# Opening two projection blocks in halves of the contraction, and staging halo V evictions in buffers of their own

## The diff under test

TensorE opens with the first half of the contraction of block 1, whose weights now arrive in pieces with the first half of the activations. ScalarE spills these eight partial sums as f32 into KV space that is not yet used. Then all of block 0 runs (its first half with two 1 MB weight loads, its second half with the second half of the activations in pieces), then the second half of block 1; VectorE adds the spilled half to each bank before its eviction. The sixteen halo V evictions go to sixteen staging buffers in KV (the part that holds own K later) and no longer wait for earlier staging buffers; VectorE starts the rotations of own K and Q only after all halo transposes.

```diff
--- before.py
+++ after.py
@@ -74,7 +74,9 @@
 NJOB = NQUADJ + 2 * NSLICE
 KINDS = [job_of(n)[0] for n in range(NJOB)]
 ROPE_AT = np.cumsum([k != "v" for k in KINDS]).tolist()
-VT_AT = [np.cumsum([k == "v" and n % 2 == par for n, k in enumerate(KINDS)]).tolist() for par in range(2)]
+VHALO = [n for n in range(NQUADJ) if KINDS[n] == "v" and n < 32]
+VT_AT = [np.cumsum([k == "v" and n % 2 == par and n >= 32 for n, k in enumerate(KINDS)]).tolist()
+         for par in range(2)]
 
 
 def fill_of(u):
@@ -175,6 +178,18 @@
             a = (g + 1) * SLOT + 2048 + tile * 128
             return KV[:, a:a + n * 128]
 
+        def vstage(n):
+            i = n - VHALO[0]
+            a = (i // 2 + 1) * SLOT + 1024 + (i % 2) * 512
+            return KV[:, a:a + 512]
+
+        def half_sum(b):
+            a = ((b // 2 + 1) * SLOT + 2048) // 2 + (b % 2) * 512
+            return KVf[:, a:a + 512]
+
+        def vsrc(n):
+            return vstage(n) if n in VHALO else raw(n)
+
         def qrot(h, tok, n):
             a = QROT0 + (h % 4) * 1024 + tok
             return R[:, a:a + n]
@@ -209,6 +224,9 @@
 
         s_q0 = [sem(f"quad0_in{c}") for c in range(16)]
         s_cst, s_csto, s_cstf = sem("halo_tables_in"), sem("own_tables_in"), sem("const_f32_in")
+        s_h = [sem(f"half_weights_in{c}") for c in range(4)]
+        s_hp, s_hs, s_ha = sem("half_sum_done"), sem("half_sum_spilled"), sem("half_sum_added")
+        s_vh = sem("v_halo_transposed")
         s_w = [[sem(f"w_in{b}_{c}") for c in range(4)] for b in range(2)]
         s_xo = [sem(f"xown_in{c}") for c in range(4)]
         s_sl = [sem(f"slice_in{c}") for c in range(4)]
@@ -231,19 +249,57 @@
         s_y = (sem("y_out0"), sem("y_out1"))
 
         def tensor_program(t):
+            def quad_mms(blk, b, k0, k1, first, last):
+                sl, half = divmod(b, 2)
+                for kc in range(k0, k1):
+                    mm = t.matmul(bank(b), wblk(blk, kc, sl * 128, 128),
+                                  XB[:, kc * 1024 + half * 512:kc * 1024 + half * 512 + 512],
+                                  start=(kc == first), stop=(kc == last))
+                return mm
+
+            def opening():
+                for c in range(8):
+                    t.wait_ge(s_q0[c], 32)
+                    for b in range(8):
+                        mm = quad_mms(1, b, 2 * c, 2 * c + 2, 0, 15)
+                        if c == 7:
+                            mm.then_inc(s_hp, 1)
+                for c in range(2):
+                    t.wait_ge(s_h[c], 16)
+                    for b in range(8):
+                        if c == 0:
+                            t.wait_ge(s_hs, b + 1)
+                        mm = quad_mms(0, b, 8 * c, 8 * c + 8, 0, 31)
+                    mm.then_inc(s_wf, 1)
+                for c in range(8, 16):
+                    t.wait_ge(s_q0[c], 32)
+                    for b in range(8):
+                        mm = quad_mms(0, b, 2 * c, 2 * c + 2, 0, 31)
+                        if c == 15:
+                            mm.then_inc(s_job, 1)
+                    if c == 11:
+                        mm.then_inc(s_wf, 1)
+                for c in range(2, 4):
+                    t.wait_ge(s_h[c], 16)
+                    for b in range(8):
+                        if c == 2:
+                            t.wait_ge(s_ev, b + 1)
+                        mm = quad_mms(1, b, 8 * c, 8 * c + 8, 16, 31)
+                        if c == 3:
+                            mm.then_inc(s_job, 1)
+                    if c == 2:
+                        mm.then_inc(s_wf, 3)
+
             def quad(q):
                 blk = q % 2
-                nchunk = 16 if q == 0 else 4
+                nchunk = 4
                 w = DC // nchunk
                 for c in range(nchunk):
-                    if q == 0:
-                        t.wait_ge(s_q0[c], 32)
-                    else:
-                        t.wait_ge(s_w[blk][c], 16 * ((q + 1) // 2 if blk else q // 2))
+                    t.wait_ge(s_w[blk][c], 16 * (q // 2))
                     if q == 4:
                         t.wait_ge(s_xo[c], 16)
                     for b in range(8):
-                        if c == 0 and q > 0:
+                        if c == 0:
                             t.wait_ge(s_ev, 8 * (q - 1) + b + 1)
                         sl, half = divmod(b, 2)
                         for kc in range(c * w, (c + 1) * w):
@@ -309,6 +365,8 @@
                 g = s // 2
                 if sg == 0:
                     lv = last_job("v", g)
+                    if s == 0:
+                        t.wait_ge(s_vh, 16 * len(VHALO))
                     t.wait_ge(s_vt[0], 16 * VT_AT[0][lv])
                     t.wait_ge(s_vt[1], 16 * VT_AT[1][lv])
                 t.wait_ge(s_pt[p % 3][0], 16 * (p // 3 + 1))
@@ -323,7 +381,8 @@
                                   start=(i == 0), stop=(i == 8))
                 mm.then_inc(s_av, 1)
 
-            for q in range(5):
+            opening()
+            for q in range(2, 5):
                 quad(q)
             filler(0, LEAD)
             for u in range(NU):
@@ -386,7 +445,7 @@
                         t.wait_ge(s_wev, (ob - 1) * 8 + tt + 1)
                     if tt == 0:
                         for c in range(4):
-                            t.wait_ge(s_w[ob % 2][c], 16 * (3 + ob // 2))
+                            t.wait_ge(s_w[ob % 2][c], 16 * (3 - ob % 2 + ob // 2))
                     wo_mm(ob, tt, tt, 0, 32).then_inc(s_wj, 1)
 
             def ffn_close(ob, tt):
@@ -399,7 +458,7 @@
             t.wait_ge(s_wev, 64)
             for ob in range(8):
                 for c in range(4):
-                    t.wait_ge(s_w[ob % 2][c], 16 * (7 + ob // 2))
+                    t.wait_ge(s_w[ob % 2][c], 16 * (7 - ob % 2 + ob // 2))
                 for tt in range(8):
                     m = ob * 8 + tt
                     if m >= 6:
@@ -432,9 +491,15 @@
             def evict(n):
                 kind = KINDS[n]
                 bk = n % 8 if n < NQUADJ else 6 + n % 2
-                a.wait_ge(s_job, n + 1)
+                if 8 <= n < 16:
+                    a.wait_ge(s_ha, n - 7)
+                else:
+                    a.wait_ge(s_job, n + 1)
+                if n in VHALO:
+                    a.activation(vstage(n), bank(bk), AF.Copy).then_inc(s_ev, 1)
+                    return
                 if n >= 2:
-                    if KINDS[n - 2] == "v":
+                    if KINDS[n - 2] == "v" and n - 2 >= 32:
                         a.wait_ge(s_vt[n % 2], 16 * VT_AT[n % 2][n - 2])
                     else:
                         a.wait_ge(s_rope, ROPE_AT[n - 2])
@@ -457,6 +522,9 @@
                 a.wait_ge(s_sp, tt + 1)
                 a.activation(part(tt), bank(6 + tt % 2), AF.Copy).then_inc(s_spd, 1)
 
+            for b in range(8):
+                a.wait_ge(s_hp, b + 1)
+                a.activation(half_sum(b), bank(b), AF.Copy).then_inc(s_hs, 1)
             for n in range(NQUADJ):
                 evict(n)
             for n in jobs_done_in(-1):
@@ -556,7 +624,20 @@
                 v.wait_ge(s_rcp, u + 1)
                 v.tensor_scalar_mul(pbuf(u), pbuf(u), rcp[:, u % 2:u % 2 + 1]).then_inc(s_pn, 1)
 
-            for n in range(NQUADJ):
+            def add_half(b):
+                v.wait_ge(s_job, 9 + b)
+                v.wait_ge(s_hs, b + 1)
+                v.tensor_add(bank(b), bank(b), half_sum(b)).then_inc(s_ha, 1)
+
+            for n in range(8):
+                rope(n)
+            add_half(0)
+            for n in range(8, 16):
+                if n < 15:
+                    add_half(n - 7)
+                rope(n)
+            v.wait_ge(s_vh, 16 * len(VHALO))
+            for n in range(32, NQUADJ):
                 if KINDS[n] != "v":
                     rope(n)
             for n in jobs_done_in(-1):
@@ -653,21 +734,37 @@
                                     nbias[:, tt:tt + 1], ALU.mult, ALU.add).then_inc(s_ov, 1)
 
         def gpsimd_program(g_):
-            for c in range(16):
+            def x_piece(c):
                 g_.dma_start(out=XB[:, c * 2048:(c + 1) * 2048], in_=xt[0][:, c * 2048:(c + 1) * 2048],
                              max_dma_last_dim=8192).then_inc(s_q0[c], 16)
-                g_.dma_start(out=R[:, c * 1024:(c + 1) * 1024], in_=wquad[0][:, c * 1024:(c + 1) * 1024],
+
+            def w_piece(blk, c):
+                a = blk * WB0 + c * 1024
+                g_.dma_start(out=R[:, a:a + 1024], in_=wquad[blk][:, c * 1024:(c + 1) * 1024],
                              max_dma_last_dim=8192).then_inc(s_q0[c], 16)
+
+            def half_load(c):
+                blk = 0 if c < 2 else 1
+                a = blk * WB0 + c * SLOT
+                g_.dma_start(out=R[:, a:a + SLOT], in_=wquad[blk][:, c * SLOT:(c + 1) * SLOT],
+                             max_dma_last_dim=8192).then_inc(s_h[c], 16)
 
             def chunk_load(blk, c, src):
```

(16 more changed lines are left out.)

## What the kernel has to compute

```python
q, k, v = x @ wq, x @ wk, x @ wv               # heads of 128; rope on q and k
scores  = einsum(q, k) * 128 ** -0.5           # key j allowed: i - 1024 < j <= i
x = layernorm(x + softmax(scores) @ v @ wo)
out = x @ W.T + b + lora[top1(x @ gate_w.T + gate_b)]   # rank 8, 16, 32 or 64 of A, B
x = layernorm(x + out)
```

## Where the time went without the edit

| What | Value |
|---|---|
| time, median of three runs | 2221.79 us |
| time of the profiled execution, and its span on the slowest core | 2238.14 us, 2236.6 us |
| spans of the eight cores | 2198.4 to 2236.6 us |
| TensorE matmul busy | 2081.5 us, 93% of the span |
| VectorE, ScalarE busy | 990.5 us, 581.5 us |
| line 250 (the five blocks), matmuls | x1280, 289.6 us busy, 50.8 us idle before |
| line 605 (PSUM plus SBUF, 128x512), mean | 691 ns |
| lines 442, 445, 446 (one 128x512 eviction), in the chain | 0.60, 0.60, 0.59 us |
| granted TensorE clock, 250 to 275 and 275 to 300 us | 0.91, 0.68 of full speed |

### Profiler output for the unedited kernel

The page is one execution under the profiler, slowest core; times in us unless marked ns, Lnnn a source line. Parts: engine busy times, 40 slices in busy tenths (PEclk is TensorE's granted clock), DMA queues, the critical chain, the costliest instruction groups (busy, mean ns, idle before and its releaser), DMA issues.

```text
span 2236.6 us, 31074 instructions; the slowest of 8 cores (2198.4 to 2236.6 us)
## 1 busy us (share of the span) xinstructions
PE 2081.5 (93%) x10688; PEld 1007.6 (45%) x10688; DVE 990.5 (44%) x2408; ACT 581.5 (26%) x990; POOL 117.9 (5%) x177
## 2 busy tenths in 40 slices
PE   6799789999999999999998687999999999999997
PEld 2344334445555444555554243444444444444443
DVE  0110006777787777878777653111113331111124
ACT  0220015545555545555555330000000000000002
POOL 4000000000000000000000000000000000000000
PEclk9999989999999999999999899999999999999999
DMA  9993955788977878887888749755547943333307
GB/s 152 170 151 58 169 95 101 122 133 136 138 130 134 134 125 125 140 136 127 133 132 148 123 80 166 136 94 94 95 76 128 175 79 75 71 72 72 71 21 298
DMA packets 407450, 269.29 MB, mean 120 GB/s; under 512 B 358272, under 2 KB 366592, under 8 KB 405248
## 3 DMA queue, kind: packets, MB, share of 16 engines
q0 software_dynamic: 49744, 162.11, 42.3%
q1 hardware_dynamic: 357552, 105.20, 26.7%
HBM read 324.24 MB, written 16.78 MB: 152 GB/s over the span
## 4 chain that ended last, share of the span: by engine, by line
PE 62%; DMA 16%; DVE 9%; issue 6%; another core or an unknown queue 4%; ACT 2%; DVEq 1%; SPq 0%; ACTq 0%; POOL 0%; POOLq 0%
PE PS L413 20%; PE PS L348 17%; DMA R<-R 12%; PE PS L267 9%; PE PS L250 8%; PE PS L322 4%; DVE PS L542 3%; DMA KV<-R 2%; DVE PS L539 2%; DMA R<-wo_r 1%; DVE R L557 1%; ACT R L473 1%; DVE PS L547 1%; PE PS L301 1%
## 5 line engine op out<-in xcount | busy, mean ns | idle before, releaser
L267 PE MATMUL PS<-XB,R 128*128 128x512 bf16 x2816 | 669.6, 381 | 1.7 <-ACT R L447 1.7
L413 PE MATMUL PS<-R,KV 128*128 128x512 bf16 x2048 | 460.9, 380 | 1.6 <-DVE XB L605 1.6
L348 PE MATMUL PS<-R,KV 128*128 128x512 bf16 x1840 | 399.2, 380 | 11.9 <-DMA R<-wo_r 11.9
L267 PEld LDWEIGHTS PS<-XB,R 128*128 128x128 bf16 x2816 | 266.9, 98 | 257.8 <-issue 7.2
L473 ACT ACTIVATE R<-PS,nmax 128x1152 bf16<-128x1152 f32 x256 | 311.9, 1218 | 246.2 <-DVE rcp L555 206.4
L250 PE MATMUL PS<-XB,R 128*128 128x512 bf16 x1280 | 289.6, 388 | 50.8 <-DMA R<-wquad 29.9
L413 PEld LDWEIGHTS PS<-R,KV 128*128 128x128 bf16 x2048 | 200.7, 98 | 244.3 <-issue 4.2
L348 PEld LDWEIGHTS PS<-R,KV 128*128 128x128 bf16 x1840 | 180.4, 98 | 230.4 <-issue 14.5
L250 PEld LDWEIGHTS PS<-XB,R 128*128 128x128 bf16 x1280 | 125.8, 99 | 214.2 <-issue 74.0
L547 DVE TENSOR_SCALAR_CACHE_REDUCE PS<-PS,nmid 128x256 f32<-128x256 f32 (+6 forms) x224 | 199.8, 892 | 44.1 <-DVE PS L542 44.1
L322 PE MATMUL PS<-R,KV 128*128 128x256 bf16 x1152 | 151.4, 278 | 66.0 <-DMA R<-R 49.9
(11 more groups left out here) (72 smaller groups left out, 1236.7 us busy)
## 6 DMA issues: line engine op xcount, KB each, us to landing
R<-wsl POOLq DMA_DIRECT2D x44, 1024.0 KB, 9.2
R<-wo_r POOLq DMA_DIRECT2D x32, 1024.0 KB, 16.8
R<-w_r POOLq DMA_DIRECT2D x32, 1024.0 KB, 14.3
R<-wquad POOLq DMA_DIRECT2D x16, 1024.0 KB, 44.0
y<-R SPq DMA_DIRECT2D x16, 1024.0 KB, 5.2
XB<-xt POOLq DMA_DIRECT2D x16, 512.0 KB, 35.7
XB<-xt POOLq DMA_DIRECT2D x4, 2048.0 KB, 24.8
XB<-xo POOLq DMA_DIRECT2D x8, 1024.0 KB, 26.2
```

The lines of the kernel that those rows point to most:

```text
L267: mm = t.matmul(bank(6 + n % 2), slot_w(i, kc), XB[:, kc * 1024 + half * 512:kc * 1024 + half * 512 + 512], start=(kc == 0), stop=(kc == D ...
L348: mm = t.matmul(bank(bk), dview[:, kc, tt * 128:(tt + 1) * 128], wblk(ob % 2, kc, 0, 512), start=(kc == k0), stop=(kc == k1 - 1))
L413: mm = t.matmul(bank(m % 6), zst, wblk(ob % 2, kc, 0, 512), start=(kc == 0), stop=False)
```

## On the chip

New time over old: 0.9934, so faster.

The changed kernel takes 2213.75 us (median of 13 runs) beside 2223.97 us of the kernel before (13 runs on the same chips): ratio 0.9934, 95% interval 0.9913 to 0.9955. By the ratio that is about 15 us, where 36 were forecast.

What follows compares the result with a forecast made beforehand. Up to the first scores TensorE was taken as the bound: 1280 matmuls need 277 us, ending at 340.4, so 63 us lost; 63 - 27 = 36 us less, the rest shifting along, gives 2186 us, between 2174 and 2203.

Steps and rivals of the forecast that it cites:

- The opening: First loads: eighth piece at 46.3 us, next load at 52.8, arrivals then ahead of TensorE; 25 us lost in all.
- Spills, adds and evictions beside the matmuls: Opening blocks: spills (0.6 us each) and adds (0.69 us each) run on engines that wait there.
- The 1 to 2 us allowed for K evictions: K evictions take 1.8 us per bank against 1.73 us of matmuls, which may cost 1 to 2 us.
- the 2.9 us that the forecast had put down for that load: Last term of the time lost in the opening, 13.1 + 9.1 + 2.9 = 25 us.
- V evictions that no longer wait: Blocks 2 to 4 find weights and free banks; three waits of 18.2 us in block 4 for V evictions go.
- the forecast sum: Up to the first scores: 63 - 27 = 36 us less, the last block ending near 304 us.
- The step that failed: Before own rotations: own activations landed by about 261 us, some 30 us ahead, so halo transposes would not hold VectorE.
- The strongest way to a slower end: VectorE held by block 3's eight transposes one by one at 19 us, ending near 400 us; kernel about 2280 us.
- Everything behind it is ordered by TensorE and should shift with it: After the last block, ending near 304 us: the rest of the kernel moves earlier with it, by the 36 us.

## Review

### Why the forecast of 2186 us missed

The main cause: the eight halo V transposes of block 3 land too late on some cores, and TensorE, which reaches the end of block 4 as early as forecast, idles there, 35.5 us on the slowest core. They are late because 8 MB of own activations and then the first own slice loads share the transfer engines with them. With the activations' loads cut to an eighth (a measurement only, as it leaves the rest of them out) the transposes land in 2.4 us and the kernel takes 2182.64 us, ratio 0.9804 to the kernel before; with the slice loads held until the transposes are in, nothing else changed, no core idles more than 8.4 us and it takes 2194.13 us, ratio 0.9812. The change itself gives 0.9934.

- The opening: right. TensorE was to run on from 52.8 us with all data ahead of it; on core 5 it ran on from 51.44 us without a wait for data until block 4 was done.
- Spills, adds and evictions beside the matmuls: right. The 1 to 2 us allowed for K evictions do not show. On cores 0, 1, 2 and 7 it is a spill that ends last ahead of block 0, after an idle time of 1.6 to 2.6 us; on the other cores the weight load ends last there, after 2.7 us, so the spills add nothing to the 2.9 us that the forecast had put down for that load.
- V evictions that no longer wait: right. 18.2 us of waits in block 4 went to none, and block 4 ended at 301.7 us on core 5, forecast 304. Where nothing stalled, the forecast sum shows: on core 3 the first scores began at 307.92 us instead of 344.20, 36.3 us earlier, and on cores 1, 4 and 7 34.8 to 39.5 us earlier.
- The step that failed: slow halo transposes were known to be able to hold VectorE, and were put at nothing, as "the own activations should have landed by about 261 us", 30 us ahead of the first own rotation, and the transposes were taken to be slow only until then. Both halves of this missed, and the second cost most of the time.
- The first half, 261 us: the last own activations landed at 268.8 to 275.0 us on the eight cores, 274.7 on core 5, so the 30 us of room were some 16 there. How 261 came about is not on record. Four loads of 2 MB from 205.8 us on, at the 6.5 us per MB that the forecast used for weights, would end at about 258 us; the two 1 MB weight chunks of block 4 that go out among them are another 13 us. This miss alone is not the loss: with the slice loads held the activations landed no earlier (272.3 to 278.3 us), and no core idled more than 8.4 us.
- The second half, transposes slow only while the activations load: on core 5 the last landed at 326.7 us, 52 us after the activations. The slice loads of 1 MB issued at 261, 275 and 289 us took the activations' place: the transfer engines stayed full and moved 61 to 95 GB/s. Holding those loads back ended it; the last transpose then landed by 281.7 us on every core.
- The strongest way to a slower end was named for the right reason, VectorE held by slow halo transposes, but as all or nothing: the eight one by one, ending near 400 us. They overlapped, at 17.7 to 46.9 us each on core 5, and the idle time came in between, and by core: 1.6 us on core 7 and 35.5 us on core 5 of one execution. The metric takes the slowest core, so most of what the other cores gained does not count.
- VectorE's wait is not the only gate. With the staging moved so that VectorE waits for no halo transpose, the kernel took 2215.67 us, ratio 0.994: own V's transposes stand in the same queue, and 33.5 us of idle time came back through ScalarE's staging buffers.
- What each half is worth: the opening alone gives a ratio of 0.9902 (0.9877 to 0.9926), the staging buffers alone 1.0023 (1.0007 to 1.0039), both together, on other chips, 0.9934 (0.9913 to 0.9955). So the gain is the opening's; that the staging buffers take some of it away again is not shown, as the intervals overlap. The old pair of staging buffers held block 4 for 16 to 18 us on every core, but no long idle time followed it.
- "Everything behind it is ordered by TensorE and should shift with it": right on five cores, not on three. From the first scores to the end core 5 took 1867.4 us before (2215.7 - 348.3) and 1869.8 us after (2215.9 - 346.1), and cores 0, 1, 4 and 7 stayed within 6.1 us as well, but cores 2, 3 and 6 took 18.9 to 23.3 us less than before. These are single executions of either kernel, and no run here shows why.

The Trainium skill, DMA: Bandwidth & Descriptors, in Queues, rings and completion order, says that a transfer engine takes turns between the queues that have work for it, a packet at a time. The direction agrees: the transposes went through, late, at 17.7 to 46.9 us on core 5 beside the loads and 2.4 us with the activations' loads cut.

What stays open: why some cores fall into the long wait and others, with the same program, do not (in ten runs the slowest of the eight cores was not always the same one), and why slice loads and transposes together move so little. The profile shows where the time went, not why: from 255 to 330 us on core 5 the packets of the queue that carries the transposes took 47.5% of the transfer engines' time for 0.89 MB, and 11.9% for 1.18 MB with the slice loads held. Holding the slices with two transposes in flight was not tried.

### What to carry to other kernels

Giving an eviction its own buffer takes away the wait for the buffer, not the transfer behind it: ask what waits for that transfer next, through the queue that it shares as well, and add up every byte that stands among the loads beside it. When a stage gets faster, the loads that its progress releases come earlier too; check whether they meet a small transfer that others wait for. And read every core: where a wait depends on shared transfers, the typical core forecasts the typical span, and the slowest one sets the time.

### What the runs showed of the hardware

- A transpose of a [128, 512] bf16 buffer landed in 2.4 us (median of eight) with the loads of own activations cut to an eighth, and in 17.7 to 46.9 us on core 5 beside the full loads of own activations and slices; its issue alone held SyncE for 1.2 to 15.7 us.
- A full share of the transfer engines is not a rate: on core 5 a share of 1.05 moved 179 GB/s, and a share of 1.72, with transposes and slice loads together, 61 GB/s.
- After the 35.5 us of idle time on core 5 the granted clock stood at 0.50 of full speed from 337 to 341 us (the lower of TensorE's two levels, 1.2 GHz of 2.4), and the first 32 matmuls took 9.00 us instead of core 3's 7.07: some 2 us on top of the wait.
